# Transposes back and the first feed-forward unit in one block, with new orders on every engine

### What does this kernel compute?

```python
x = x + attention(layernorm(x))
x = x + mixing(layernorm(x), k, skip, ctx, ctx)
xt = layernorm(x).reshape(2048, 512)
gate = xt @ Wg.T                    # Wg, Wu: 4096 x 512, decoded from 4-bit codes and scales
up = xt @ Wu.T
inter = gelu_tanh(gate) * up
x = x + (inter @ Wd.T)              # Wd: 512 x 4096
```

### What does the change do?

The block of transposes back is gone; its work goes into the feed-forward block. Eight tiles come back at first through four banks (banks b and c and two of the banks of the down product), eight more one by one through two banks between the first pair's work. Transposed operands go through three banks in turn (`x_bank`), where before unit 0's later pairs had one, and the down products of the first three pairs use the other two banks, tile by tile. Operand halves are kept in segments of the old arrays that are free by then. ScalarE begins with a Gelu instruction on one column and with the weights' high halves, which stood behind the first normalizing before. The first pair's order is new on all engines (the second product now comes before the sixth), and so is that of the other three pairs of unit 0. Units 1 to 15 keep their order.

```diff
-        with ExitStack() as banks:
-            pT = [banks.enter_context(nc.psum_tensor(f"p_back{r}", [P, KC, P], F32)) for r in range(4)]
...
-                @block.tensor
-                def _(pe):
-                    for n, (b, t) in enumerate(tiles):
-                        if n >= len(pT):
-                            pe.wait_ge(s_added, n - len(pT) + 1)
-                        for c in range(KC):
-                            last = nc.tensor.transpose(pT[n % len(pT)][:, c, :], vT[:, c, b, t * P:(t + 1) * P], ident)
-                        last.then_inc(s_back, 1)
...
-                        if 1 <= n <= 2 * Q:
-                            dve.wait_ge(s_added, n)
-                            moments = norm.moments(X, n - 1)
...
+        FOUR = 8
...
+        def back_bank(n):
+            return (pB, pC, pD[0], pD[1])[n % 4] if n < FOUR else pD[n % 2]
+        def down_bank(g, tb, t):
+            return pD[t % 2] if g == 0 and tb < TB - 1 else pD[t]
...
-        def x_bank(tb, k):
-            banks = [pT, *pD] if tb < 2 else [pT]
-            bank = banks[k % len(banks)]
+        def x_bank(j):
+            bank = (pT, pD[2], pD[3])[j % 3]
...
             @block.tensor
             def _(pe):
+                def back(*tiles):
+                    for n in tiles:
+                        if n >= FOUR:
+                            pe.wait_ge(s_added, n - 1)
+                        else:
+                            past(pe, s_added, n - 3)
+                        bank = back_bank(n)
+                        bank = bank[:] if n >= FOUR or n % 4 > 1 else bank[:].rearrange("p e t -> p (e t)")
+                        for c in range(KC):
+                            last = nc.tensor.transpose(bank[:, c * P:(c + 1) * P],
+                                                       vT[:, c, n // TT, n % TT * P:(n % TT + 1) * P], ident)
+                        last.then_inc(s_back, 1)
+                def transposes(tb, *at):
+                    for k in at:
+                        made = {T1: s_t1, T2: s_t2, T3: s_t3, T4: s_t4}.get(k)
+                        if made is None:
+                            pe.wait_ge(norm.s_xn, BT * tb + (BT if k == B22 else BT // 2))
+                        else:
+                            pe.wait_ge(made, tb + 1)
+                        j = XOPS * tb + k
+                        past(pe, s_xlo, j - 2)
+                        for i in range(2):
+                            for e in range(2):
+                                last = nc.tensor.transpose(x_bank(j)[:, e, i * P:(i + 1) * P],
+                                                           x_operand(tb, k)[:, i, :].rearrange("p (j e) -> p j e", e=2)[:, :, e], ident)
+                        last.then_inc(s_tr, 1)
...
+                def down_by_tiles(tb, tiles):
+                    pe.wait_ge(s_hlo, tb * 2 + 2)
+                    if tb == 0:
+                        pe.wait_ge(s_wlo, DOWN + 1)
+                        pe.wait_ge(s_added, TILES)
+                    for t in tiles:
+                        past(pe, s_acc, tb * BT + t - 1)
+                        for n in range(2):
+                            down_tile(0, 0, tb, n, t)
...
+                def first_pair():
+                    back(*range(FOUR))
+                    transposes(0, B11, B21, B22)
+                    back(8, 9)
+                    product(0, 0, 0, pA, A11, B11, s_p1)
+                    transposes(0, T1)
+                    pe.wait_ge(s_added, FOUR)
+                    product(0, 0, 0, pB, A12, B21, s_p2)
+                    transposes(0, T3)
+                    back(10)
+                    pe.wait_ge(s_q1, 1)
+                    product(0, 0, 0, pA, S4, B22, s_p3)
+                    transposes(0, T2)
+                    back(11)
+                    pe.wait_ge(s_c11, 1)
+                    product(0, 0, 0, pB, S1, T1, s_p5)
+                    transposes(0, T4)
+                    product(0, 0, 0, pC, S2, T2, s_p6)
+                    back(12)
+                    transposes(1, 0)
+                    back(13)
+                    pe.wait_ge(s_u2, 1)
+                    product(0, 0, 0, pC, A21_S3, T3, s_p7)
+                    transposes(1, 1)
+                    back(14)
+                    pe.wait_ge(s_v, 1)
+                    product(0, 0, 0, pB, A22, T4, s_p4)
+                    transposes(1, 2)
+                    back(15)
+                    transposes(1, 3, 4, 5, 6)
+                def early_pair(tb):
+                    def ahead(k):
+                        if tb < TB - 1:
+                            transposes(tb + 1, k)
+                    pe.wait_ge(s_c12, tb)
+                    product(0, 0, tb, pA, A11, B11, s_p1)
+                    ahead(0)
+                    pe.wait_ge(s_u3, tb)
+                    product(0, 0, tb, pC, S2, T2, s_p6)
+                    ahead(1)
+                    pe.wait_ge(s_c21, tb)
+                    product(0, 0, tb, pB, A12, B21, s_p2)
+                    ahead(2)
+                    down_by_tiles(tb - 1, (0, 1))
+                    ahead(3)
+                    pe.wait_ge(s_c11, tb + 1)
+                    product(0, 0, tb, pB, S1, T1, s_p5)
+                    pe.wait_ge(s_q1, tb + 1)
+                    product(0, 0, tb, pA, S4, B22, s_p3)
+                    ahead(4)
+                    pe.wait_ge(s_u2, tb + 1)
+                    product(0, 0, tb, pC, A21_S3, T3, s_p7)
+                    ahead(5)
+                    down_by_tiles(tb - 1, (2, 3))
+                    pe.wait_ge(s_v, tb + 1)
+                    product(0, 0, tb, pB, A22, T4, s_p4)
+                    ahead(6)
...
             @block.scalar
             def _(act):
...
+                def first_pair():
+                    nc.scalar.activation(q1[:, 0, 0:1], ident[:, 0:1], ACT.Gelu_apprx_tanh)
+                    decoded_hi(act, 0, 0, 0, True)
+                    decoded_hi(act, 0, 0, 1, True)
+                    normed_block(0)
+                    x_high(0, B11, B21, B22, T1)
+                    first_product(0)
+                    x_high(0, T3, T2)
+                    normed_block(1)
+                    x_high(0, T4)
+                    x_high(1, 0)
+                    gelu(0, 0)
+                    x_high(1, 1)
+                    hidden_high(0, 0)
+                    x_high(1, 2)
+                    gelu(0, 1)
+                    normed_block(2)
+                    x_high(1, 3, 4)
+                    decoded_hi(act, 0, 0, DOWN, True)
+                    x_high(1, 5, 6)
...
             @block.vector
             def _(dve):
...
+                def first_pair(written):
+                    def bn(*tiles):
+                        for n in tiles:
+                            moments(n, written)
+                    add(0)
+                    for n in range(1, BT + 1):
+                        add(n)
+                        bn(n - 1)
+                    add(5)
+                    bn(4)
+                    add(6)
+                    bn(5)
+                    norm.shifts(dve, 0)
+                    decoded_lo(dve, 0, 0, 0)
+                    decoded_lo(dve, 0, 0, 1)
+                    x_low(0, B11, B21, B22)
+                    add(7)
+                    bn(6)
+                    x_low(0, T1)
+                    add(8)
+                    bn(7)
+                    sum_c11(0)
+                    x_low(0, T3)
+                    add(9)
+                    x_low(0, T2)
+                    norm.shifts(dve, 1)
+                    add(10)
+                    bn(8)
+                    sum_u2(0)
+                    sum_v(0, pB)
+                    sum_c12(0)
+                    add(11)
+                    bn(9)
+                    x_low(0, T4)
+                    add(12)
+                    bn(10)
+                    x_low(1, 0)
+                    sum_c22_u3(0)
+                    hidden(0, 0)
+                    add(13)
+                    bn(11)
+                    x_low(1, 1)
+                    add(14)
+                    bn(12)
+                    sum_c21(0)
+                    hidden_low(0, 0)
+                    norm.shifts(dve, 2)
+                    x_low(1, 2)
+                    add(15)
+                    bn(13, 14)
+                    hidden(0, 1)
+                    bn(15)
+                    bits(written, 0, DOWN)
+                    x_low(1, 3)
+                    values(written)
+                    weights.scaled(0, DOWN)
+                    x_low(1, 4, 5)
+                    norm.shifts(dve, 3)
+                    decoded_lo(dve, 0, 0, DOWN)
+                    x_low(1, 6)
+                def early_pair(tb, written):
+                    def ahead(*at):
+                        if tb < TB - 1:
+                            x_low(tb + 1, *at)
+                    def previous(*tiles):
+                        add_tiles(0, tb - 1, *tiles)
+                    ahead(0)
```

(198 more changed lines are left out.)

328 lines of the change are left out of this document (114 added, 214 removed).

### What did one profiled run look like?

One profiled execution on the slowest core, in us unless ns is written; L12 is line 12 of the kernel. 1 busy time (PEld: TensorE's weight loads), 2 busy tenths in 40 slices (PEclk: granted clock), 3 DMA queues, 4 the chain that ended last, 5 costly groups with the idle time before them and its releaser, 6 DMA issues.

```text
span 1596.9 us, 27149 instructions
## 1 busy us (share of the span) xinstructions
PE 1438.1 (90%) x10976; PEld 981.0 (61%) x10976; DVE 1402.1 (88%) x2021; ACT 563.7 (35%) x877; POOL 461.3 (29%) x353
## 2 busy tenths in 40 slices
PE   4688788859999964769999999999999999999998
PEld 2556556524444433647777777777777777777775
DVE  5789898748999996679999999999999999999975
ACT  3677667722222202522222322323222232232221
POOL 3556566736666633211101001001011110100100
PEclk8899999979999985989999999999999999999999
DMA  7467643211111101000101000000010110000002
GB/s 255 142 190 196 185 129 108 82 45 48 40 40 40 40 0 40 1 27 27 40 20 35 28 27 27 28 27 27 28 35 19 37 31 28 28 27 28 1 1 106
DMA packets 69204, 90.39 MB, mean 57 GB/s; under 512 B 5684, under 2 KB 38964, under 8 KB 68568
## 3 DMA queue, kind: packets, MB, share of 16 engines
q1 hardware_dynamic: 61680, 69.77, 14.2%
q10 hardware_dynamic: 7400, 18.89, 4.4%
HBM read 61.31 MB, written 27.26 MB: 55 GB/s over the span
## 4 chain that ended last, share of the span: by engine, by line
PE 56%; DVE 4%; ACT 1%; issue 1%; POOL 0%; DVEq 0%; ACTq 0%; POOLq 0%
PE ff_p_down L1355 20%; PE ff_p_b L1337 11%; PE ff_p_a L1337 10%; PE ff_p_c L1337 10%; PE ff_p_xT L1337 5%; DVE ctx_transposed L1532 1%; DVE residual L1526 1%; DVE ff_gate_up L1566 0%; ACT norm_t L1438 0%; DVE magnitude_bits L862 0%; PE ff_p_xT L1323 0%; DVE sign_bits L863 0%; DVE ff_gate_up L1545 0%; DVE ff_w_lo L1262 0%; DVE ff_w_lo L1260 0%
## 5 line engine op out<-in xcount | busy, mean ns | idle before, releaser
L1447 ACT ACTIVATE ff_gate_up<-ff_gate_up 128x512 f32<-128x512 f32 x128 | 80.7, 630 | 513.4 <-DVE ff_gate_up L1566 513.4
L886 POOL TENSOR_TENSOR weight_sums<-weights 128x256 f32<-128x256 f32 x32 | 28.6, 893 | 737.5 <-DVE weights L873 737.5
L1015 PE MATMUL p_conv<-pairs_hi,toeplitz_halves 128*128 128x512 f16 x640 | 195.0, 383 | 11.7 <-POOL pairs_lo L1034 11.4
L1355 PE MATMUL ff_p_down<-ff_down_hi,norm_t 128*128 128x512 f16 x512 | 194.5, 380 | 1.4 <-DVE ctx_transposed L1550 1.1
L1355 PE MATMUL ff_p_down<-ff_down_lo,norm_t 128*128 128x512 f16 x512 | 194.3, 380 | 0.0
L1355 PE MATMUL ff_p_down<-ff_down_hi,ctx_transposed 128*128 128x512 f16 x512 | 194.3, 379 | 0.0
L344 POOL TENSOR_TENSOR p_lo<-p,p_hi 128x512 f16<-128x512 f32 x128 | 152.8, 1197 | 120.5 <-ACT p_hi L583 120.2
L1337 PE MATMUL ff_p_b<-norm_t,ff_w_hi 128*128 128x256 f16 x528 | 145.9, 276 | 23.9 <-DVE ff_gate_up L1566 23.9
L1526 DVE SCALAR_TENSOR_TENSOR residual<-ff_p_down,residual 128x512 f32<-128x512 f32 x256 | 163.9, 682 | 0.9 <-PE ff_p_down L1355 0.9
L1034 POOL TENSOR_TENSOR pairs_lo<-pairs,pairs_hi 128x2048 f16<-128x2048 f32 x32 | 130.5, 4080 | 82.2 <-DVE pairs L1046 82.2
L1337 PE MATMUL ff_p_c<-norm_t,ff_w_hi 128*128 128x256 f16 x512 | 140.8, 275 | 6.6 <-DVE ctx_transposed L1532 6.6
(11 more groups left out here) (188 smaller groups left out, 3642.9 us busy)
## 6 DMA issues: line engine op xcount, KB each, us to landing
qk_rows<-qk SPq DMA_DIRECT2D x96, 128.0 KB, 2.0
qk_stacked<-qk_rows SPq DMA_DIRECT2D x64, 192.0 KB, 2.8
codes<-packed SPq DMA_DIRECT2D x48, 256.0 KB
code_scales<-scales SPq DMA_DIRECT2D x48, 256.0 KB
toeplitz_rows<-norm_t ACTq DMA_DIRECT2D x16, 640.0 KB, 5.1
toeplitz_halves<-toeplitz_rows SPq DMA_DIRECT2D x32, 256.0 KB, 3.1
ctx_natural<-ctx_natural_in ACTq DMA_DIRECT2D x8, 512.0 KB, 3.7
ctx_transposed<-ctx_t ACTq DMA_DIRECT2D x4, 1024.0 KB, 6.3
```

Source lines behind the costliest of these rows:

```text
L886: pool_.tensor_tensor(s1, a21, a22, ALU.add).then_inc(self.s_s1, 1)
L1015: last = nc.tensor.matmul(pY[r][:, c * PAIRS:(c + 1) * PAIRS], toe[:, g % TR, half, cols], v_[:, g % KR, pairs_of], start=(n == 0), stop=( ...
L1355: last = nc.tensor.matmul(pD[t][:], h_[:, tb % 2, n, t * P:(t + 1) * P], w_[:, r, n, :], start=(n == 0 and m == 0), stop=(n == 1 and m == 2))
L1447: nc.scalar.activation(cc[:, n, 0], cc[:, n, 0], ACT.Gelu_apprx_tanh, scale=GU_OUT).then_inc(s_gelu, 1)
```

### How fast was the old version?

| what | value |
|---|---|
| median of three runs | 1602.12 us |
| profiled execution, its own time | 1598.76 us |
| its span | 1596.9 us |
| busy: PE / DVE / ACT / POOL | 1438.1 / 1402.1 / 563.7 / 461.3 us |
| end of the mixing's last VectorE instruction (L1053) | about 582.6 us |
| first and last tile added back (L1128) | 584.84 and about 600.9 us |
| end of unit 0's split gate and up weights (L1262) | 610.5 us |
| longest wait of TensorE in unit 0, ends (L1337, bank b) | 15.5 us, at 634.85 us |
| last low operand half of the second pair (L1532) | ends about 652.3 us |
| TensorE without a gap | from 720 us on |

### Faster or slower?

Change in run time: -1.3%.

The changed kernel takes 1580.9 us, the median of four runs (1577.55 to 1583.26); the kernel before took 1601.26 us (four runs). The ratio is 0.9873, with a 95% interval of 0.9846 to 0.9901.

What follows compares the result with a forecast made beforehand. The prediction took VectorE to have the most work between the mixing and the second unit, with TensorE full afterwards. An earlier start (11 us) plus three banks (9 us) gave 20 us, so 1602 becomes 1582 us, range 1571 to 1592 us.

Steps and rivals of the forecast that it cites:

- 11 and 9: Unit 0: 11 us from an earlier first product, 9 us from three operand banks in pairs two and three.
- TensorE is full from the second unit on: From unit 1 to the end: no product gets shorter, so only time between the mixing and that unit can go.
- VectorE's list stays the same in size: Mixing's end to unit 1: VectorE's instructions nearly the same in number and size; only idle time, some 32 us, can go.
- The ceiling of 1567 us: Whole kernel: the best time if VectorE's some 32 us of idle time before unit 1 all went.
- The first product starts 11 us sooner: Start of unit 0: first product near 599 instead of 610 us; the first pair keeps this lead without adding to it.
- A lump of VectorE work ahead of one sum: First pair: moments of the last eight tiles delay a sum, the largest part of bank b's 23.9 us wait.
- Three banks give back 9 of the 13.3 us: Pairs two and three: overlapping operand steps on TensorE, ScalarE and VectorE recover 9 us of VectorE's wait over eighteen operands.
- The other side: Transposes back ahead of products: eight late ones waiting 1.2 us each, nothing won elsewhere, end at 1612 us; slower had chance 0.04.

### Why was the prediction right in its time, and where a step of it missed?

The main cause: the stretch between the mixing and the second unit became 20 us shorter, and two parts of the rewriting share it about evenly. With the start and the first pair put back as before on all engines, the end came 10.0 us later (counted from the mixing's last reduction in the traces); with pairs two to four put back, 9.3 us later; the whole change is 19.7 us. Each of these is read from one trace, and such readings move by about 2 us between traces of the same work; by the times' ratios to the kernel before the two losses are some 7 and 9 us, each uncertain by some 5 us either way. The prediction had 11 and 9. The early Gelu instruction cannot be a third part of this size: in the kernel before, the table load that this instruction moves (1.28 us on ScalarE) ended ahead of a wait of 17.5 us.

- **TensorE is full from the second unit on, and nothing there changes.** So it was: 871.3 us from the reading of the second unit's first product to the end before, 871.9 us after.
- **VectorE's list stays the same in size; only its idle time can go.** This step missed. VectorE's idle time in the stretch fell by 9.9 us, and its busy time by 10.4 us, with the same work but for one instruction of 0.7 us. The largest piece are the bit instructions that decode weights (`magnitude_bits`, `sign_bits`): 16 of them in the stretch took 12.5 us before and 6.7 after. Before, eight of them stood beside GpSimd's sums and took 0.89 to 1.49 us instead of 0.42. With the start and the first pair put back, four of them took 4.3 us again instead of 1.7. How much of these 10.4 us reaches the end was not measured by itself. The ceiling of 1567 us, built on idle time alone, had no ground. The groups before, then after (busy us, mean ns, idle before):

```profile
L862 DVE TENSOR_SCALAR magnitude_bits<-codes 128x512 uint16<-128x512 uint16 x8 | 6.5, 809 | 0.0
...
L863 DVE TENSOR_SCALAR sign_bits<-codes 128x512 uint16<-128x512 uint16 x8 | 6.0, 750 | 0.0
```

```profile
L863 DVE TENSOR_SCALAR sign_bits<-codes 128x512 uint16<-128x512 uint16 x8 | 3.4, 419 | 0.0
L862 DVE TENSOR_SCALAR magnitude_bits<-codes 128x512 uint16<-128x512 uint16 x8 | 3.3, 419 | 0.0
```

- **The first product starts 11 us sooner, near 599 us, and the first pair adds nothing to this.** The start was mis-sized: the first matmul came at 601.2 instead of 607.4 us (the 610 is where the weights' last low half ended; the product had begun before it), and ScalarE read the product 6.9 us sooner. The operand and the weights of the product were ready at 598.4 us, so what held it until 601.2 is the two transposes back that stand ahead of it in TensorE's list, the second of which waited 1.16 us for an add; the step had put that at nothing. The list of the pair then won some 3 us: its last operand half ended 10.2 us sooner, close to the 10.0 us that the run with the old start and first pair lost. With only the weights' high halves put back behind the first normalizing, the kernel lost 6.6 us; with only the eight tiles no longer spread, 3.5 us. These do not add up to the whole with the others: each alone already delays the first product by 6 to 7 us.
- **A lump of VectorE work ahead of one sum holds the second use of bank b.** The wait was there and went: 23.9 us before, none after, and 15.6 us of it again with the old start and first pair. But a wait's length is not its price, and this price stays open. With the decoding alone put back ahead of that sum the second pair's first product came 2.6 us later and the end 2.2 us later, hardly more than such readings move by themselves, and the time, 1580.1 us against 1580.9, showed no loss clear of noise.
- **Three banks give back 9 of the 13.3 us that VectorE waits for ScalarE's halves.** Pairs two to four are worth 9.3 us, but the step priced the banks as if they worked alone, and from a row that mixes: 3.0 of the 13.3 us belong to operands of the first two pairs, which had five banks. The other 10.3 us all went, while VectorE's wait for bank b's products rose from 6.2 to 12.4 us. With the new orders and one bank for the operands of pairs three and four the kernel took 1601.1 us, as long as before; with the old orders and one bank in pairs two to four 1588.7 us. The old orders with three banks were not run, so the banks by themselves have no price. The new orders put transposes between products in TensorE's list, and with one bank ten of them waited 26.8 us in all. Part of the 9.3 us is no bank at all: with the old later pairs TensorE waited 8.1 us in the fourth pair for a sum behind the decoding, which the new order also moved.
- **The other side: eight transposes back that wait for adds, 1.2 us each.** Five of the eight waited, 4.8 us in all and 2.1 at most. What they cost at the end was not measured, save that one of them is the wait that held the first product.

So the time was met by two terms of nearly the right size, and partly by luck: the 11 us of the first, all of it put into the start, came as 7 us there and some 3 us in the pair, the 9 us of the second were priced from banks alone, and busy time that the sum left out went as well.

### What carries over to other kernels?

Buffers and order are one decision: an engine that works its list in order can be given work between its products with profit only if the buffers let each piece pass without a long wait: with one bank instead of three for the operands of the last two pairs the whole gain of 20 us was lost. Price a part of a rewriting by undoing it alone and then undoing its complement; if the two losses add up to the whole, the split is sound, while the lead at a mark inside the pipeline counts work that has only moved behind the mark (here the second pair's first product was read 14.4 us sooner, while putting back all that lies ahead of it cost 10.0). And read traces of a late change from the last point that all kernels share: the mixing's last reduction, ahead of which nothing differs, began between 574.2 and 590.9 us in nine traces.

### What did the runs show of the hardware?

Some of VectorE's instructions are longer while GpSimd runs its own, and the profile counts the difference as busy time. The kernel before, VectorE and then GpSimd in the same stretch (start, us, instruction):

```profile
628.10 0.96 DVE L862 TENSOR_SCALAR magnitude_bits<-codes 128x512 uint16<-128x512 uint16 x1
628.98 1.48 DVE L863 TENSOR_SCALAR sign_bits<-codes 128x512 uint16<-128x512 uint16 x1
630.39 1.48 DVE L862 TENSOR_SCALAR magnitude_bits<-codes 128x512 uint16<-128x512 uint16 x1
631.79 0.41 DVE L863 TENSOR_SCALAR sign_bits<-codes 128x512 uint16<-128x512 uint16 x1
```

```profile
627.51 1.27 POOL L1288 TENSOR_TENSOR ff_xn_odd<-ff_xn_odd 128x512 f32<-128x512 f32 x1
628.74 1.45 POOL L1290 TENSOR_TENSOR ff_x_sums<-ff_xn_odd,ff_x_sums 128x512 f32<-128x512 f32 x1
630.26 1.32 POOL L1292 TENSOR_TENSOR ff_x_sums<-ff_xn_odd,ff_x_sums 128x512 f32<-128x512 f32 x1
```

The fourth, which begins when GpSimd is done, takes 0.41 us; each of the three before it ends 0.27 to 0.29 us after the GpSimd instruction that ran when it began. The same four take 0.42 to 0.43 us each in the changed kernel, where GpSimd is idle beside them. It is not so for every kind: the moments (L917) take 0.68 us in the changed kernel both beside GpSimd (616.36 us) and without it (588.86 us). The Trainium skill, "SBUF — State Buffer", section "Who interferes with whom", says that the two engines share a pair of ports, that the one which comes first holds it for its whole instruction, and that a VectorE instruction of this kind can need it; the rows agree, 0.42 us alone and 1.48 us behind GpSimd.

The clock of TensorE rises at different moments in executions of the same list. In the trace of the changed kernel the first product runs at the lower level (1.2 GHz, granted clock 0.50, 0.21 us a matmul), and in the trace of a variant that differs only behind this product at the higher (2.4 GHz, 1.00, 0.11 us), after the same instructions. That moved a mark by about 2 us, so single traces of this kernel settle no smaller differences.
